# Projections of the next head interleaved with the score tiles of each head, in an eight-core attention and expert layer

## The diff under test

The projections of head h+1 (and a share of the V of the next pair) are cut into 160 units of one 512-column matmul or two 256-column ones and issued between the score tiles of head h, ten for each tile, into PSUM banks 4 to 6. The sums of the exponentials are accumulated by VectorE in fp32, rounded to bf16 and summed across partitions by two matmuls a head. The rows of Wq and Wk are reordered on the host so that the rotary halves are partitions 0 to 63 and 64 to 127; VectorE multiplies them crosswise, and the swap matmul is gone. x is loaded in two token halves, with all 14 blocks of head 0 and the first V computed as it arrives. q and k weights come in one transfer a head, one head ahead, V a pair ahead. Wo goes into the token halves of x as the last projections free them. The maxima for the shift are taken on all partitions. Removed functions stand above and are left out here.

```diff
+    def nblk(h):
+        return 10 if h < 14 else 6 if h == 14 else 0
+
+    def first_unit(h, kc):
+        if h == 0:
+            return 24 + (136 * kc) // 16
+        return 10 * kc
+
+    def done_step(h, j):
+        u = 16 * j + 15
+        if h == 0 and u < 24:
+            return -1
+        return max(k for k in range(16) if first_unit(h, k) <= u)
...
+    def pe_start(t):
+        for dc in range(NDC):
+            if dc % 4 == 0:
+                t.wait_ge(wss[dc // 4], 32)
+            t.wait_ge(xss[dc], 16)
+            for b in range(8):
+                if 3 <= b < 7:
+                    for p in range(2):
+                        i = pe_mm(t, bank(BANK0[b])[:, p * 256:p * 256 + 256],
+                                  A(xT, dc * S + (2 * (b - 3) + p) * 128, 128),
+                                  A(wv[0], dc * 256, 256), dc == 0 and p == 0, dc == NDC - 1)
+                else:
+                    q = b if b < 3 else 3
+                    i = pe_mm(t, bank(BANK0[b]), A(wqk[0], dc * 256 + (q // 2) * 128, 128),
+                              A(xT, dc * S + (q % 2) * 512, 512), dc == 0, dc == NDC - 1)
+                if dc == NDC - 1:
...
+                    i = pe_mm(t, bank(BANK0[b]), A(wqk[0], dc * 256 + 128, 128),
+                              A(xT, dc * S + 1024 + (b - 8) * 512, 512), dc == 0, dc == NDC - 1)
+                else:
+                    for p in range(2):
+                        i = pe_mm(t, bank(BANK0[b])[:, p * 256:p * 256 + 256],
...
+    def pe_sq(t, m):
+        t.wait_ge(sem.dve_sq, m + 1)
+        if m == 0:
+            t.wait_ge(sem.act_ev, 7)
+        elif m % 6 == 0 and m >= 12:
+            t.wait_ge(sem.act_ln, 2 * (m // 6 - 1))
+        else:
+            t.wait_ge(sem.dve_max, m)
+        pe_mm(t, bank(7), ones_sq.ap(), sqb[m % 2].ap(), True, True).then_inc(sem.pe_sq, 1)
+
+    def pe_unit(t, h, u):
+
+        j, r = u // 16, u % 16
+        n = 10 * h + j
+        b = 4 + n % 3
+        if r == 0:
+            t.wait_ge(sem.act_ev, n + 12 if n >= 3 else n + 11)
+        if j < 6:
+            q = which(h, j)
+            if j == 0 and r == 0:
+                t.wait_ge(wqks[(h + 1) % 2], 16 * ((h + 1) // 2 + (h + 1) % 2))
+            i = pe_mm(t, bank(b), A(wqk[(h + 1) % 2], r * 256 + (0 if q < 2 else 128), 128),
+                      A(xT, r * S + (q if q < 2 else q - 2) * 512, 512), r == 0, r == 15)
+        else:
+            g = h // 2 + 1
+            tc = (h % 2) * 8 + (j - 6) * 2 + r // 8
+            if j == 6 and r == 0:
+                t.wait_ge(wvs[g % 2], 16 * ((g + 1) // 2))
+            for dc in range(2 * (r % 8), 2 * (r % 8) + 2):
+                i = pe_mm(t, bank(b)[:, (tc % 2) * 256:(tc % 2) * 256 + 256],
+                          A(xT, dc * S + tc * 128, 128), A(wv[g % 2], dc * 256, 256),
+                          dc == 0 and tc % 2 == 0, dc == NDC - 1)
+        if r == 15:
+            i.then_inc(sem.pe_blk, 1)
+
+    def pe_units(t, h, lo, hi):
+        for u in range(lo, hi):
+            if u < 16 * nblk(h):
+                pe_unit(t, h, u)
+            if u % 16 == 8 and 2 <= u // 16 < 8 and nblk(h) > 0:
+                pe_sq(t, 6 * h + 6 + u // 16 - 2)
+
...
+    def pe_scores(t, h, kc):
+        i = 16 * h + kc
+        if kc == 0:
+            t.wait_ge(sem.dve_rope, 6 * (h + 1))
+        if i == 0:
+            t.wait_ge(sem.act_ev, 10)
+        elif h == 14 and kc == 13:
+            t.wait_ge(sem.act_ev, 160)
+        elif two_pairs(h, kc) and (h, kc) != (14, 12):
+            t.wait_ge(sem.act_exp, i - 1)
+        else:
+            t.wait_ge(sem.act_exp, i)
+        for qb in range(2):
+            ins = pe_mm(t, bank(2 * spair(h, kc) + qb), A(kbuf[h % 2], kc * 128, 128),
+                        A(qbuf[h % 2], qb * 512, 512), True, True)
+        ins.then_inc(sem.pe_sc, 1)
+
+    def pe_pv(t, h, kc):
+        i = 16 * h + kc
+        t.wait_ge(sem.act_exp, i + 1)
+        if kc == 0:
+            if h == 0:
+                t.wait_ge(sem.act_ev, 14)
             else:
...
+    def pe_den(t, h, qb):
+        t.wait_ge(sem.dve_accb, h + 1)
+        if qb == 0:
+            t.wait_ge(sem.dve_max, min(6 * h + 12, 96))
+            if h == 15:
+                t.wait_ge(sem.act_ln, 30)
         else:
...
     def pe_head(t, h):
         if h == 0:
+            for u in range(24):
+                pe_unit(t, 0, u)
+                if u in (8, 16):
+                    pe_sq(t, 3 + u // 8)
+        for kc in range(NDC):
+            lo, hi = first_unit(h, kc), first_unit(h, kc + 1)
             pe_scores(t, h, kc)
+            if kc > 0:
+                pe_pv(t, h, kc - 1)
+            elif h > 0:
+                pe_pv(t, h - 1, 15)
+            if h > 0 and kc < 2:
+                pe_units(t, h, lo, lo + 5)
+                pe_den(t, h - 1, kc)
+                pe_units(t, h, lo + 5, hi)
+            else:
+                pe_units(t, h, lo, hi)
...
+    def dve_qk(v, m):
+
+        h, j = m // 6, m % 6
+        a = which(h - 1, j)
+        col = (a if a < 2 else a - 2) * 512
+        e, tcb, tsb = ebl[m % 3], tc_[m % 2], ts_[m % 2]
+        v.wait_ge(sem.act_ev, ev_qk(m) + 1)
+        if m >= 2:
+            v.wait_ge(sem.pe_sq, m - 1)
+        v.tensor_tensor(sqb[m % 2].ap(), e.ap(), e.ap(), ALU.mult).then_inc(sem.dve_sq, 1)
+        if m == 0:
+            v.wait_ge(sem.rope, 32)
+        if m >= 2:
+            v.wait_ge(sem.dve_rope, m - 1)
+        v.tensor_tensor(tcb.ap(), e.ap(), A(ck_sb, col, 512),
+                        ALU.mult).then_inc(sem.dve_tc, 1)
+        v.tensor_tensor(tsb.ap()[0:64, :], e.ap()[64:128, :], A(sk_sb, col, 512)[64:128, :],
+                        ALU.mult).then_inc(sem.dve_ts, 1)
+        v.tensor_tensor(tsb.ap()[64:128, :], e.ap()[0:64, :], A(sk_sb, col, 512)[0:64, :],
+                        ALU.mult).then_inc(sem.dve_ts, 1)
+        v.wait_ge(sem.dve_tc, m + 1)
+        v.wait_ge(sem.dve_ts, 2 * m + 2)
         if h >= 2:
             v.wait_ge(sem.pe_sc, 16 * (h - 1))
...
+    def dve_sum(v, h, kc):
+        i = 16 * h + kc
+        v.wait_ge(sem.act_exp, i + 1)
+        if kc == 1:
+            if h > 0:
+                v.wait_ge(sem.dve_accb, h)
+            v.tensor_tensor(acc.ap(), ex[(i - 1) % 4].ap(), ex[i % 4].ap(),
+                            ALU.add).then_inc(sem.dve_acc, 1)
         else:
+            v.wait_ge(sem.dve_acc, 15 * h + kc - 1)
+            v.tensor_tensor(acc.ap(), acc.ap(), ex[i % 4].ap(),
+                            ALU.add).then_inc(sem.dve_acc, 1)
+
+    def dve_total(v, h):
+        v.wait_ge(sem.dve_acc, 15 * h + 15)
+        if h > 0:
+            v.wait_ge(sem.pe_den, 2 * h)
+        v.tensor_copy(accb.ap(), acc.ap()).then_inc(sem.dve_accb, 1)
+
+    def dve_raw(v, h):
+        v.wait_ge(sem.pe_pv, 16 * h + 16)
+        if h > 0:
+            v.wait_ge(sem.dve_pr, 2 * h)
+        v.tensor_copy(raw.ap(), pb[1].ap()).then_inc(sem.dve_raw, 1)
+
...
+    def dve_head(v, h):
+        for kc in range(NDC):
+            if kc == 0 and h > 0:
+                dve_total(v, h - 1)
+                dve_raw(v, h - 1)
+            if kc > 0:
+                dve_sum(v, h, kc)
+            if h > 0 and 1 <= kc < 3:
+                dve_scale(v, h - 1, kc - 1)
+            if h < 15:
+                for j in range(6):
+                    if done_step(h, j) == kc - 1:
+                        dve_qk(v, 6 * (h + 1) + j)
+                for j in range(6):
+                    if sq_step(h, j) == kc - 1:
+                        dve_norm(v, 6 * (h + 1) + j)
+                if sq_step(h, 5) == kc - 1:
+                    dve_bound(v, h + 1)
+                if sq_step(h, 5) == kc - 3:
+                    dve_shift(v, h + 1)
 
...
+    def act_qk(s, m):
+        h, j = m // 6, m % 6
+        a = which(h - 1, j)
+        e = ev_qk(m)
+        s.wait_ge(sem.pe_blk, e + 1)
+        if m >= 3:
+            s.wait_ge(sem.dve_rope, m - 2)
+            s.wait_ge(sem.dve_sq, m - 2)
+        b = BANK0[e] if m < 6 else 4 + (e - NB0) % 3
+        s.activation(ebl[m % 3].ap(), bank(b), AF.Identity,
+                     bias=A(bqc if a < 2 else bkc, h, 1)).then_inc(sem.act_ev, 1)
+
+    def act_values(s, g, b):
+        e = ev_v(g, b)
+        s.wait_ge(sem.pe_blk, e + 1)
+        if g >= 2:
+            s.wait_ge(sem.pe_pv, 32 * (g - 1))
+        src = BANK0[e] if g == 0 else 4 + (e - NB0) % 3
+        s.copy(A(vbuf[g % 2], b * 512, 512), bank(src)).then_inc(sem.act_ev, 1)
+
...
+    def act_exp(s, h, kc):
+        i = 16 * h + kc
+        s.wait_ge(sem.pe_sc, i + 1)
+        if kc == 0:
+            s.wait_ge(sem.dve_mq, h + 1)
+        if i >= 4:
+            s.wait_ge(sem.pe_pv, i - 3)
+            s.wait_ge(sem.dve_acc, exp_used(i - 4))
+        s.activation(ex[i % 4].ap(), pb[spair(h, kc)].ap(), AF.Exp, bias=mq[h % 2].ap(),
+                     scale=SCALE).then_inc(sem.act_exp, 1)
+
+    def act_head(s, h):
+        for kc in range(NDC):
+            act_exp(s, h, kc)
```

(195 more changed lines are left out.)

299 lines of the change are left out of this document (72 added, 227 removed).

## The program it belongs to

```
def _apply_rotary(x, cos, sin):
    x1 = x[..., 0::2]
    x2 = x[..., 1::2]
    out1 = x1 * cos - x2 * sin
    out2 = x1 * sin + x2 * cos
    return jnp.stack([out1, out2], axis=-1).reshape(x.shape)
q = proj(Wq, bq)
k = proj(Wk, bk)
v = proj(Wv, bv)
q = _apply_rotary(q, cos, sin)
k = _apply_rotary(k, cos, sin)
attn = jnp.einsum('bhqd,bhkd->bhqk', q, k) * scale
attn = jax.nn.softmax(attn, axis=-1)
out = jnp.einsum('bhqk,bhkd->bhqd', attn, v)
out = out.transpose(0, 2, 1, 3).reshape(b, s, d)
attn_out = jnp.einsum('bsd,ed->bse', out, Wo) + bo
x = _layernorm(x + attn_out)
h1 = jnp.einsum('th,efh->tef', x, W1)
h3 = jnp.einsum('th,efh->tef', x, W3)
g = jax.nn.silu(h1) * h3 * expert_w[:, :, None]
out = jnp.einsum('tef,ehf->th', g, W2)
x = _layernorm(x + out)
```

## Baseline

| | |
|---|---|
| measured time, median of 3 | 2346.76 us (2333.45 to 2538.63) |
| span of the profiled execution, slowest core | 2347.3 us |
| spans of the 8 cores in it | 2310.1 to 2347.3 us |
| TensorE busy | 1711.5 us (73%) |
| VectorE busy | 467.0 us (20%) |
| ScalarE busy | 587.2 us (25%) |
| GpSimd busy | 326.0 us (14%) |

### Its profile

One profiled execution on the slowest core, in us unless ns is written; L12 is line 12 of the kernel. 1 busy time (PEld: TensorE's weight loads), 2 busy tenths in 40 slices (PEclk: granted clock), 3 DMA queues, 4 the chain that ended last, 5 costly groups with the idle time before them and its releaser, 6 DMA issues.

```text
span 2347.3 us, 23362 instructions; the slowest of 8 cores (2310.1 to 2347.3 us)
## 1 busy us (share of the span) xinstructions
PE 1711.5 (73%) x8897; PEld 841.5 (36%) x8897; DVE 467.0 (20%) x637; ACT 587.2 (25%) x758; POOL 326.0 (14%) x336
## 2 busy tenths in 40 slices
PE   3377677878779778777787757763099696978980
PEld 2233433534436335334353313331044243434440
DVE  0022023122230231222312303332011010111103
ACT  0034133244144342441342321110011010111113
POOL 1200000000000000000100111102033232333310
PEclk9799799999999999999989978876599898999995
DMA  8999998376673883666730396329936999697438
GB/s 149 169 107 112 121 114 114 42 90 86 77 95 46 106 105 44 86 89 73 96 48 1 58 179 167 114 87 167 161 64 167 286 248 299 173 298 214 72 54 304
DMA packets 72186, 298.14 MB, mean 127 GB/s; under 512 B 19984, under 2 KB 20112, under 8 KB 58896
## 3 DMA queue, kind: packets, MB, share of 16 engines
q0 software_dynamic: 65024, 254.48, 64.9%
q1 hardware_dynamic: 7056, 42.18, 4.9%
HBM read 607.09 MB, written 121.63 MB: 310 GB/s over the span
## 4 chain that ended last, share of the span: by engine, by line
PE 61%; DMA 17%; DVE 6%; ACT 6%; issue 5%; another core or an unknown queue 4%; ACTq 0%; POOL 0%; DVEq 0%; POOLq 0%; SPq 0%
PE pb L224 60%; DMA xg<-x_rows,gidx 6%; DMA y_rows<-ost,sidx 3%; DMA xT<-x_t 3%; ACT scr_bf L812 2%; DMA wo_sb<-wo_t 2%; ACT scr_bf L832 1%; DMA wg_sb<-wg_t 1%; DVE scr_bf L502 1%; PE pb L406 1%; DVE scr_f L480 1%; DVE msc L506 1%; DVE scr_f L482 1%; DVE fst L733 1%
## 5 line engine op out<-in xcount | busy, mean ns | idle before, releaser
L224 PE MATMUL pb<-xT,wslab 128*128 128x512 bf16 x1536 | 350.5, 386 | 44.6 <-DMA wg_sb<-wg_t 27.4
L224 PE MATMUL pb<-scr_bf,ones_sq 128*128 128x512 bf16 x608 | 236.4, 402 | 123.3 <-DVE scr_bf L502 117.3
L832 ACT ACTIVATE scr_bf<-pb,mq_sb 128x1024 bf16<-128x1024 f32 x256 | 283.5, 1114 | 157.8 <-PE pb L224 104.2
L224 PE MATMUL pb<-wslab,xT 128*128 128x256 bf16 x2048 | 241.0, 281 | 67.0 <-DMA bvc<-bv 26.3
L224 PEld LDWEIGHTS pb<-wslab,xT 128*128 128x128 bf16 x2048 | 205.2, 101 | 102.8 <-issue 72.3
L224 PE MATMUL pb<-qbuf,kbuf 128*128 128x512 bf16 x512 | 166.7, 409 | 94.7 <-ACT scr_bf L832 47.8
L224 PEld LDWEIGHTS pb<-xT,wslab 128*128 128x128 bf16 x1536 | 152.2, 99 | 231.8 <-issue 57.6
L224 PE MATMUL pb<-scr_bf,vbuf 128*128 128x512 bf16 x512 | 205.6, 402 | 0.0
L224 PE MATMUL pb<-w_b,xgT 128*128 128x512 bf16 x704 | 158.0, 383 | 23.0 <-DMA w_b<-we_bf,widx 23.0
L224 PE MATMUL pb<-w_a,xgT 128*128 128x512 bf16 x768 | 171.1, 381 | 0.2 <-DVE xgT L716 0.2
L224 PE MATMUL pb<-wo_sb,aoT 128*128 128x512 bf16 x512 | 132.7, 426 | 30.0 <-DMA wo_sb<-wo_t 27.4
(11 more groups left out here) (138 smaller groups left out, 1253.0 us busy)
## 6 DMA issues: line engine op xcount, KB each, us to landing
we_bf<-we_t POOLq DMA_DIRECT2D x72, 1024.0 KB, 39.2
w_a<-we_t POOLq DMA_DIRECT2D x6, 2048.0 KB, 58.2
w_b<-we_t POOLq DMA_DIRECT2D x6, 2048.0 KB, 46.3
wslab<-wv_t POOLq DMA_DIRECT2D x8, 1024.0 KB, 11.9
xT<-x_t POOLq DMA_DIRECT2D x16, 512.0 KB, 7.2
wslab<-wq_t POOLq DMA_DIRECT2D x8, 1024.0 KB, 11.7
wslab<-wk_t POOLq DMA_DIRECT2D x8, 1024.0 KB, 16.3
ybuf<-x_rows SPq DMA_DIRECT2D x8, 1024.0 KB, 10.8
```

The source lines that it names most:

```text
L224: return t.matmul(o, lhsT, rhs, start=first, stop=last, skip_group_check=True)
L832: s.activation(A(scr_bf, 1024 - (kc % 2) * 1024, 1024), pb[kc % 2].ap(), AF.Exp, bias=mq_sb.ap()[:, 6:7], scale=SCALE).then_inc(sem.act_ex ...
```

## Measured

Change in run time: -11.2%.

The kernel after takes 2085.02 us (median), the kernel before 2346.45 us in the same comparison; the ratio is 0.8884, interval 0.8844 to 0.8924. It is faster, by 261 us, but 200 us short of the 1885 us that were forecast, and outside the range.

What follows compares the result with a forecast made beforehand. Before, engines taking turns bounded attention; after, DMA (53.5 us a head) and TensorE (51) would. Start 88 us, 14 heads 756, last two 60, output projection dense from about 930, 937 behind: 1867, plus 20 of stalls, 1885 us (1820 to 1965).

Steps and rivals of the forecast that it cites:

- 54 us a head: Middle heads of attention: expected time each, above TensorE's 51 us for 232 matmuls and DMA's 53.5 us; 14 heads, 756 us.
- VectorE 42 us a head, under TensorE but near: Middle head: 15 sums, 18 us, beside some 24 us of rotary halves, maxima and copies; 42 us, under TensorE's 51.
- a head needs 6.3 of them, 53.5 us: DMA in a middle head: 6.3 transfers of 1 MB (4.8 conversions, 1.5 of weights), 8.5 us each, 53.5 us.
- The rate of 124 GB/s: DMA rate when busy, from 83 GB/s at a share of 0.67; gives 8.5 us for a 1 MB transfer.
- 80 us, not 60: End of attention: the last two heads, without full projections, were to take 60 us.
- the start 97, not 88: Start of the kernel: x, the first weights and head 0 were to last to about 88 us.
- 25 us that had been set aside for Wo: Between attention's end near 905 us and the dense output projection from about 930, as Wo queues behind conversions.
- 950 us, not 937: Everything behind the dense start of the output projection (1410 us in the kernel before): 937 us, expected to stay.

## Looking back

### Why the prediction was wrong

The forecast was 1885 us (1820 to 1965), by 54 us a head; measured were 2085 us and 68.3 us a head. In short: the kernel became 261 us faster mostly because projections now run between the score tiles and while x arrives, and it stayed 200 us above the forecast mostly because VectorE's program puts a short maximum, for which TensorE waits, behind longer work that nobody waits for. Putting the maxima first, and nothing else, gave 142 of these 200 us.

- **What made the kernel faster.** The direction and the cause of the gain were forecast rightly: with the next head's projections between the scores the engines stop taking turns for whole stages. 14 heads fell from 78.2 to 68.3 us each (140 us); the last two take 80 instead of 156 us, since head 0 is projected while x arrives (76 us); the output projection no longer waits for Wo (37 us); the start is 12 us shorter. The sum is 265 us, the measured gain 261 (264 in the profiled spans). Fewer matmuls alone are the smaller part: with 30 of the summing matmuls of a head taken out of the kernel before, and nothing in their place, its ratio was 0.9768 (0.9741 to 0.9795), 54 us; with 32 matmuls a head put back into the changed kernel (every score matmul twice) it lost 61 us. The other 200 us are what is left after these; no run separates the interleaving, the missing rotary permutation and the earlier loads, so that their share is argued from these sums and not shown.

- **The step that failed: "VectorE 42 us a head, under TensorE but near", so off the path.** The size was right, 43.2 us measured in a head. But a sum over a head says nothing on when a result is there. In two steps of each head the program gives VectorE a newly evicted block (square, three rotary products, a sum) ahead of the maximum of an older one, and TensorE's next norm matmul waits for that maximum with the scores and the rest of its program behind it: 6.2 and 5.5 us a head, 12.5 us with a short one, 163.6 us over 13 heads. With the maxima put ahead of the block in VectorE's program, and nothing else changed, the kernel took 1932.3 us, a ratio to the kernel before of 0.8278 (0.8237 to 0.8318) instead of 0.8884: 142 us, and inside the range that was forecast. A head took 58.0 us, and attention ended 141 us earlier. This order is the main cause of the miss.

- **How a head adds up.** A step of the dense part has the work of 14 matmuls of 512 columns in 3.03 us, 0.216 us each, so 232 are 50.2 us. The waits for VectorE are 12.5. Behind each of the two long waits the granted clock fell to its lower level: the 18 matmuls behind the first took 6.7 us where 3.9 was their price at full clock, the 12 behind the second 4.8 instead of 2.6, 5.0 us together. The sum is 67.7, measured 68.3. The forecast had no term for the clock.

```profile
510.00:517.70 7.70, 1.56 (x8) 0.50 (x6) 7.10 (x11) 1.52 (x2) 0.00 (x0) 0.94 1.01 111
517.70:521.09 3.39, 3.37 (x9) 1.15 (x10) 0.00 (x0) 0.45 (x1) 0.00 (x0) 0.50 0.99 114
521.09:524.46 3.37, 3.37 (x12) 1.27 (x10) 1.82 (x2) 0.67 (x1) 0.00 (x0) 0.64 0.97 101
524.46:528.50 4.04, 4.04 (x20) 1.86 (x19) 1.96 (x3) 1.69 (x3) 0.00 (x0) 1.00 0.98 112
```

  (Stretches of the kernel after: length, busy TensorE, weight loads, VectorE, ScalarE, GpSimd, then granted clock, DMA share, GB/s.) In the first stretch TensorE has nothing to do for 6.2 us; the clock is at its lower level, 0.50 (1.2 GHz), in the next, and back at 1.00 (2.4 GHz) from 524.46 on.

- **VectorE's amount of work was the weaker cause.** Taking 13.6 of its 43.2 us a head away (sums of 64 instead of 1024 columns, which leaves the denominators incomplete) brought 4.8 us a head, and attention ended 76 us earlier; changing the order brought 10.2 us a head and 141 us. With both, a middle head took 52.3 us, at a clock of 1.00.

- **A second step that was too low: "a head needs 6.3 of them, 53.5 us", so 54 us a head.** A head issues five conversions and 1.5 MB of weights, 6.5 transfers of 1 MB and not 6.3. The rate of 124 GB/s was worked out from a mean share of 0.67; with the engines at a share of 1.01 it was 119 GB/s over 13 heads, 8.8 us for 1 MB instead of 8.5. That makes 57 us a head, an estimate from these two numbers, close to the 58.0 us of the kernel with the maxima first. Heads of 52.3 us were seen with the shorter sums as well, but only while transfers piled up behind them: 13 heads took 54.6 us on average, in some TensorE waited up to 8.4 us for the next weights, attention was over at 932 us, and TensorE then waited 47.5 us for Wo, so that the kernel ended at 1936.7 us and not at 1885. What is left of the miss with the maxima first lies here; it is seen in rates, shares and waits, not isolated by a run.

- **The interleaving as written kept the idle time.** In the kernel before a head was 78.2 us with 268 matmuls, 58.0 us of work and 20.2 of anything else; after, 68.3 us with 50.2 of work and 18.1 of anything else. The time without work stayed nearly the same and changed its cause. That also makes extra matmuls cheap: with every score matmul issued twice, 6.9 us more a head, a head took only 3.5 to 4.0 us more.

- **Other terms.** The two heads that are left beside 14 full ones took 80 us, not 60; the start 97, not 88: the second head's weights, issued at 61.7 us behind the last of x, took 35 us to land, and TensorE waited 3.4 us for them at its end. The output projection started as soon as attention ended, so 25 us that had been set aside for Wo were not used in the kernel as changed. What follows took 950 us, not 937: the forecast counted it from 1410 us, when the kernel before had already done 12 us of its output projection.

### What to carry to other kernels

When work of a later stage is put between the tiles of an earlier one, don't compare only the busy sums of the engines: for each wait in the middle of the in-order program of the busiest engine, list what stands ahead of its release in the other engine's program, in that very step. Put short operations that another engine waits for (a maximum that frees a bank) ahead of long ones that nobody needs yet. And once an engine's waits are gone, ask which steady stream behind it, here the conversions in the same queue as Wo, was only hidden by them.

### What the runs showed of the hardware

- A rotary product on 64 partitions takes as long as one on 128: 0.69 us each for 64x512 and for 128x512, so the two crosswise halves cost twice the one they replace.
- After a wait of 6.2 us TensorE's granted clock stood at 0.50 for the next 3.4 us and was at 1.00 again 6.8 us behind the wait; with waits of at most 1.7 us it was 1.00 over a whole head, with all eight cores at the same work.
- At a DMA share of 1.01 the mix of casting loads and conversions moved 119 GB/s over 13 heads in two kernels (115 to 122 in single heads), a little under the 124 that mean share and mean rate of a stage with a share of 0.67 had given.
